# A Strassen-Winograd matmul with a gate, eight cores: three convolutions instead of two, taps made early, the first weight unit in halves, a shorter warm-up

## The chip, the cores and the metric

One Trainium2 chip, all 8 cores, one batch element on each; the cores exchange nothing. The metric is device time in microseconds (us) of the slowest core, lower is better.

## What is computed

```python
def _L0_cond_ref(x, adapter_ids, weight):
    w = weight[adapter_ids]                       # one 2048 x 2048 matrix of 16 per batch element
    return jnp.einsum('bsi,boi->bso', x, w)
def _L1_cond_ref(x, length, conv_w):              # T = 2048 columns, 512 rows, K = 5 taps
    mask = (jnp.arange(T)[None, :] < length[:, None]).astype(x.dtype)
    y = jnp.einsum('bet,bt->be', x, mask) / length.astype(x.dtype)[:, None]
    yc = lax.conv_general_dilated(y[:, None, :], conv_w, window_strides=(1,), padding=[(2, 2)], ...)[:, 0, :]
    return x * jax.nn.sigmoid(yc)[:, :, None]
x = x + _L0_cond_ref(x, itok_B_0_15, L0_cond_weight)      # x: (8, 512, 2048)
x = x + _L1_cond_ref(x, itok_B_9_3973, L1_cond_conv_w)
```

All is float32. Per core: a 512 x 2048 by 2048 x 2048 product plus its own input, then the sum of each row over the first `length` columns, a five-tap convolution of these 512 sums along the rows, a sigmoid, and a scaling of each row by 1 + gate.

## The kernel before, in words

**The product.** x + xW is x(I + W): the identity is added to the diagonal squares of the weight blocks (`add_ident`, L577). The output is computed as 2 x 2 blocks, for two `PAIRS` of column blocks (n = 0, 1; each pair has two chunks of 512 columns), with seven products in place of eight. `ORDER = (1, 2, 5, 3, 6, 7, 4)` numbers them; each is done for n = 0 and then for n = 1, in four units (v = 0 to 3). Operands are sums of blocks: of x, made on DVE by `sum_of_x` (S1 to S4, L569), and of the weights, which the gathers accumulate into `wblk` on the way (names T1 to T4). Each float32 operand is split into a rounded part, `hi`, made on ACT (`w_hi` L420, `x_hi` L411), and the rest, `lo`, made on DVE (`lo_w` L582, `lo_x` L592). A unit on PE (`product_unit`, L864) is then 8 matmuls of 128x512 with `hi` weights and 4 with `lo` weights. `ring_hi` and `ring_lo` hold five units; the last five that don't fit go to free x areas.

**The last product.** Product 4 is done by row tile: `tile_unit(n, 0, v)` for row tile 2 of the output, both n, then `tile_unit(n, 1, v)` for row tile 3. Row tiles 0 and 1 are complete before it.

**The gate.** Sums of a row tile are collected column chunk by column chunk in `part` (DVE: `sum_tile`, `sum_u3`, `sum_c21`), joined by `join_sums`, and a convolution (`convolve(k)`, L917, three matmuls with the band matrices) turns the sums into the gates of the tiles. A row near the lower edge of a tile needs sums of the next tile, so rows 96 to 127 (`LATE`) of a tile are opened with the next one. Convolution 0 opens tile 0 and the `EARLY` rows of tile 1; convolution 1 opens the `LATE` rows of tile 1, and tiles 2 and 3 whole. So that it need not wait for row tile 3, the part of its sums that product 4 brings is worked out another way: `sum_t4` (L647) takes masked sums of the weight operand T4, 8 for each n, on DVE; ACT and DVE split them in two; `sum_last_product` (L907) multiplies x by them in 16 small matmuls. The band matrices are made from the taps by `add_taps` (L687, L690), and the masks of `sum_u3` by `count_columns` (L656, L658). `prepare_lengths` (L674) is the first to need `length` and `taps`, which SP loads (L295, L296) after the last of x has landed.

**What sets the order.** Every engine runs a list written out by hand, in program order; semaphores tie them. GpSimd (POOL) issues all gathers of weights (L351: four units of the first block, 512 KB each; L335: pieces of 1 MB) and most loads of x (L342). SP, POOL and ACT issue the stores (L281).

**The start.** While the first data comes, PE runs a warm-up on a constant tile: `WARM` matmuls of 128x256 (L923) and four of 128x512 (L927), in float32, of which each shows in the trace as two passes. They end where `product(0, 1)` begins.

**The end.** PE's order is: row tile 2, then `tile_unit(0, 1, v)` with `sum_last_product` after v = 1 and `convolve(1)` after v = 2, then `tile_unit(1, 1, v)`. ACT (L447) and DVE (L669) scale parts listed in `ACT_PARTS` and `DVE_PARTS`, each followed by its store; DVE's last two parts, of 256 columns, wait for the last matmul.

Of the kernel before, what the change touches and what calls it, by code (L numbers as in the profile page):

```python
# [14 lines left out]
P = 128  # L15
# [6 lines left out]
KT = 8  # L22
# [32 lines left out]
S_MADE = [(s, q) for s in ("S1", "S2", "S4", "S3") for q in range(2)]  # L55
# [6 lines left out]
WARM = 14  # L62


def lora_gate_program(nc, x, adapter, length, weight, taps_in, out):
# [4 lines left out]
    units_table = weight.rearrange("a b p (u k) -> (a b p u) k", u=2)  # L70

# [22 lines left out]
    with ExitStack() as ctx:  # L94
# [18 lines left out]
        counted = sb("counted", [P, PAIRS, ROWS], BF16)  # L113
# [5 lines left out]
        unit_f = sb("unit_f", [P, UNITS])  # L119
        unit_at = sb("unit_at", [P, UNITS], I32)  # L120
# [6 lines left out]
        part = sb("part", [P, ST, 2 * CHUNKS])  # L127
        t4_sums = sb("t4_sums", [P, KT, PAIRS])
        t4_parts = sb("t4_parts", [P, KT, 2, PAIRS], F32R)
        sums = sb("sums", [P, ST + 2])  # L130
        gate = sb("gate", [P, 2, 3])
        gate1 = sb("gate1", [P, 2, 3])
# [10 lines left out]
        first_loaded = [sem(f"first_loaded{v}") for v in range(UNITS)]  # L143
# [87 lines left out]
        def wait_block(engine, n, name, v):  # L231

            if (n, name) == (0, "B11"):
                engine.wait_ge(first_loaded[v], 16)
            else:
                slot = SLOT[name]
                earlier = CHAIN[slot].index(name) - (n == 0 and slot == 0)
                engine.wait_ge(w_loaded[n][slot][v // 2], 16 * (earlier + 1))
# [15 lines left out]

        CONV_AT = [psum[:, V[1], 0, 0:2], psum[:, V[0], 0, 0:3]]
        T4_SUMS_AT = psum[:, V[0], 1, 0:CHUNKS]

        def chunks(first, last):
# [6 lines left out]
                     (1, 2, ALL, chunks(0, 0), True), (1, 2, ALL, chunks(1, 1), False),  # L265
                     (1, 1, LATE, chunks(0, 1), False), (1, 3, ALL, chunks(1, 1), False),
                     (1, 3, ALL, chunks(0, 0), True)]
        DVE_PARTS = [(1, 2, ALL, chunks(2, 2), True), (1, 2, ALL, chunks(3, 3), False),
                     (1, 1, LATE, chunks(2, 3), False), (1, 3, ALL, chunks(3, 3), False),
                     (1, 3, ALL, slice(2 * ROWS, 2 * ROWS + HALF), True),  # L270
                     (1, 3, ALL, slice(2 * ROWS + HALF, 3 * ROWS), True)]
# [15 lines left out]
        def _(sp):  # L287
# [6 lines left out]
            sp.wait_ge(x_loaded[A22][1], 16)  # L294
# [713 lines left out]
```

## Time and profile before

| what | value |
|---|---|
| runs shown | 178.29, 178.46, 203.72 us; median 178.46 us |
| the profiled execution | 179.19 us |
| span of its slowest core, from first to last instruction | 177.6 us |
| spans of all cores | 173.9 to 177.6 us |
| PE busy | 168.4 us, 95% of the span |
| DVE busy | 134.6 us, 76% |
| ACT busy | 88.2 us, 50% |

The slowest core of the profiled execution is core 4. Between its span and the time of the execution lie 1.6 us outside the program's instructions. Times within the profile are counted from the span's start.

### The profile page before, as it was taken

Reading aid. Unit: us, or ns where it says so; the run is one execution under the profiler, and the core shown is the slowest. Engines: PE = TensorE matmul, PEld = TensorE weight load, DVE = VectorE, ACT = ScalarE, POOL = GpSimd, SP = SyncE. Lnnn points to the kernel's source line nnn. Section 1 sums busy time; section 2 is a strip of 40 time slices with the busy share of each in tenths; the row PEclk is TensorE's granted clock in tenths of the full one; section 3 lists DMA queues with packets and bytes.
Section 4 is the critical chain, followed back from the end, with each engine's and each line's share of the span. In section 5 each row is a group of like instructions: output and inputs, shape, how many; then the busy total and the mean of one; then the engine's idle time right before and its main releaser. Section 6 shows DMA issues by size and latency. Waiting matters only on the chain.

```text
span 177.6 us, 2441 instructions; the slowest of 8 cores (173.9 to 177.6 us)
## 1 busy us (share of the span) xinstructions
PE 168.4 (95%) x736; PEld 138.2 (78%) x736; DVE 134.6 (76%) x198; ACT 88.2 (50%) x93; POOL 53.0 (30%) x50
## 2 busy tenths in 40 slices
PE   5999999999999999999999999999999999999940
PEld 4866888888888888888888888888888888889820
DVE  0209594693799489999998898999999999990510
ACT  3238462873664446768266486343349960001800
POOL 4778883542022603345332331230000000000400
PEclk9999999999999999999999999999999999999997
DMA  5899999999999999999999999999992074000596
GB/s 102 197 291 385 307 332 349 329 336 289 215 214 213 220 386 299 297 223 208 212 227 210 208 214 223 210 208 220 218 201 44 0 284 129 4 0 0 149 216 168
DMA packets 7213, 37.91 MB, mean 213 GB/s; under 512 B 1216, under 2 KB 1472, under 8 KB 3648
## 3 DMA queue, kind: packets, MB, share of 16 engines
q0 software_dynamic: 5456, 33.43, 75.2%
q1 hardware_dynamic: 1600, 4.20, 8.5%
q10 hardware_dynamic: 144, 0.13, 0.2%
q8 instruction: 6, 0.10, 0.2%
q14 instruction: 7, 0.06, 0.1%
HBM read 33.56 MB, written 4.19 MB: 213 GB/s over the span
## 4 chain that ended last, share of the span: by engine, by line
PE 95%; POOL 1%; DVE 0%; DVEq 0%; issue 0%; POOLq 0%
PE psum L864 86%; PE psum L923 5%; PE psum L927 2%; PE psum L907 1%; PE psum L917 1%; POOL column L325 0%; DVE x L669 0%; DVEq L94 0%; POOL band L323 0%; POOL piece_f L318 0%; POOL unit_f L320 0%; DVEq L854 0%; POOLq L972 0%
## 5 line engine op out<-in xcount | busy, mean ns | idle before, releaser
L864 PE MATMUL psum<-ring_hi,xs 128*128 128x512 f32 x408 | 101.8, 390 | 0.0
L864 PEld LDWEIGHTS psum<-ring_hi,xs 128*128 128x128 f32 x408 | 76.5, 188 | 16.3 <-issue 0.5
L420 ACT CAST ring_hi<-wblk 128x1024 fp32r<-128x1024 f32 x51 | 53.1, 1052 | 51.9 <-PE psum L864 28.2
L582 DVE TENSOR_TENSOR ring_lo<-wblk,ring_hi 128x1024 fp32r<-128x1024 f32 x51 | 61.6, 1222 | 10.0 <-ACT ring_hi L420 8.7
L335 POOL DMA_INDIRECT wblk<-weight,piece_at x26 | 41.8, 1606 | 62.9 <-DVE ring_lo L582 53.0
L864 PE MATMUL psum<-ring_lo,xs 128*128 128x512 f32 x204 | 55.0, 389 | 0.0
L864 PEld LDWEIGHTS psum<-ring_lo,xs 128*128 128x128 f32 x204 | 38.3, 188 | 7.9
L592 DVE TENSOR_TENSOR xs<-xs,xs 128x1024 fp32r<-128x1024 f32 x14 | 16.7, 1220 | 6.4 <-ACT xs L411 6.4
L411 ACT CAST xs<-xs 128x1024 fp32r<-128x1024 f32 x14 | 14.5, 1046 | 7.9 <-DMA xs<-x 6.5
L281 POOL DMA_DIRECT2D out<-x x3 | 1.9, 624 | 48.7 <-DVE x L669 48.5
L864 PE MATMUL psum<-xs 128*128 128x512 f32 x60 | 14.5, 393 | 0.0
L864 PEld LDWEIGHTS psum<-xs 128*128 128x128 f32 x60 | 11.1, 188 | 2.3
L569 DVE TENSOR_TENSOR xs<-xs,xs 128x1024 f32<-128x1024 f32 x8 | 9.7, 1219 | 3.5 <-DMA xs<-x 3.5
L923 PE MATMUL psum<-column 128*128 128x256 f32 x28 | 9.3, 512 | 2.2 <-POOL column L325 2.2
L647 DVE SCALAR_TENSOR_TENSOR junk<-column,len_rel,wblk 128x512 bf16<-128x512 f32 x16 | 11.3, 745 | 0.0
L923 PEld LDWEIGHTS psum<-column 128*128 128x128 f32 x28 | 7.4, 268 | 3.7 <-issue 2.2
L623 DVE SCALAR_TENSOR_TENSOR junk<-column,len_rel,x 128x512 bf16<-128x512 f32 x12 | 8.5, 746 | 0.0
L531 ACT CAST t_parts<-t_sums 128x16 fp32r<-128x16 f32 x1 | 0.2, 206 | 13.1 <-DVE junk L647 13.1
L447 ACT ACTIVATE x<-x,gate 128x512 f32<-128x512 f32 (+3 forms) x5 | 6.6, 1319 | 0.1
L577 DVE TENSOR_TENSOR wblk<-wblk,ident 128x256 f32<-128x256 f32 x14 | 5.3, 419 | 1.4 <-DMA wblk<-weight,piece_at 1.4
L669 DVE TENSOR_SCALAR x<-psum,gate 128x256 f32<-128x256 f32 (+1 forms) x3 | 1.6, 569 | 6.0 <-PE psum L864 3.9
L582 DVE TENSOR_TENSOR xs<-wblk,xs 128x1024 fp32r<-128x1024 f32 x5 | 6.0, 1219 | 0.0
(55 smaller groups left out, 61.1 us busy)
## 6 DMA issues: line engine op xcount, KB each, us to landing
xs<-x POOLq DMA_DIRECT2D x6, 512.0 KB, 18.6
xs<-x SPq DMA_DIRECT2D x2, 512.0 KB, 5.0
out<-x SPq DMA_DIRECT2D x1, 1024.0 KB, 4.1
out<-x SPq DMA_DIRECT2D x1, 768.0 KB, 4.3
out<-x SPq DMA_DIRECT2D x1, 512.0 KB, 4.0
out<-x POOLq DMA_DIRECT2D x1, 512.0 KB, 6.4
out<-x SPq DMA_DIRECT2D x2, 256.0 KB, 7.8
wblk<-weight,piece_at POOLq DMA_INDIRECT x26, 25.4
```

The costliest lines, as they stand in the source:

```text
L335: nc.gpsimd.indirect_dma_start(out=wblk[:, n, slot, half * PIECE:(half + 1) * PIECE], out_offset=None, in_=pieces_table, in_offset=bass.In ...
L411: nc.scalar.copy(xr_half(AREA[r][0], q), x_half(SOURCE[r], q)).then_inc(x_hi_ready, 1)
L420: nc.scalar.copy(hi_at(n, r, v), w_unit(n, OPERAND[r], v)).then_inc(hi_ready, 1)
L447: nc.scalar.mul(to, of, by).then_inc(scaled_act, 1)
L569: nc.vector.tensor_tensor(x_half(to, q), x_half(a, q), x_half(c, q), op).then_inc(s_made, 1)
L577: nc.vector.tensor_tensor(squares, squares, ident[:, None, :].to_broadcast([P, 2, P]), ALU.add).then_inc(ident_added, 1)
L582: nc.vector.tensor_tensor(lo_at(n, r, v), w_unit(n, OPERAND[r], v), hi_at(n, r, v).bitcast(F32), ALU.subtract).then_inc(lo_ready, 1)
L592: nc.vector.tensor_tensor(xr_half(AREA[r][1], q), x_half(SOURCE[r], q), xr_half(AREA[r][0], q).bitcast(F32), ALU.subtract).then_inc(x_lo_r ...
L623: nc.vector.scalar_tensor_tensor(out=next_junk(), in0=column[:, :], scalar=len_rel[:, m:m + 1], in1=of, op0=ALU.is_lt, op1=ALU.mult, accum ...
L647: nc.vector.scalar_tensor_tensor(out=next_junk(), in0=column[:, :], scalar=len_rel[:, 2 * n:2 * n + 1], in1=w_unit(n, "T4", k // 2)[:, k % ...
L864: mm = nc.tensor.matmul(psum[:, acc, h, :], xs[AREA[r][x_part]][:, rows], w[:, j * ROWS:(j + 1) * ROWS], start=first and j == 0, stop=last ...
L923: nc.tensor.matmul(psum[:, V[1], 0, :HALF], column[:, :P], column[:, :HALF], start=True, stop=True)
```

## The change

**Start.** `WARM` goes from 14 to 11. The first weight unit (n = 0, B11, v = 0) is gathered in two halves of 256 KB, unit 1 as before, and units 2 and 3 in one piece of 1 MB: four gathers as before. ACT rounds the first unit half by half, and PE runs the first unit as four matmuls on the first half, four on the second, and the four with `lo`. The copy of product 1 (called P1 in the change's name) into its second accumulator, `take_e1(0)`, stands on ACT before `x_hi(2, 0)` and no more behind `w_hi(0, 2, 0)`.

**Lengths and taps.** SP loads them as soon as the second piece of the first block has landed. `prepare_lengths` stands between the two `lo_x(2, q)`, the first two taps between the sums of x, and the other taps and the masks before product 5 of n = 1. S2 of the first x half is made before S1 of the second.

**End.** A third convolution. Convolution 1 follows the first unit of row tile 3 and opens the `LATE` rows of tile 1 and the `EARLY` rows of tile 2; it needs row tile 2 only. Convolution 2 follows the second unit of (n = 1, row tile 3) and opens the `LATE` rows of tile 2 and tile 3 whole. Row tile 3 of n = 0 is now summed from PSUM once done (`sum_c21(0, 1)`), so `sum_t4` is left for n = 1 only: 8 instead of 16. `sum_last_product` multiplies two columns instead of four.

```diff
-S_MADE = [(s, q) for s in ("S1", "S2", "S4", "S3") for q in range(2)]
+S_MADE = [("S1", 0), ("S2", 0), ("S1", 1), ("S2", 1), ("S4", 0), ("S4", 1), ("S3", 0), ("S3", 1)]
-WARM = 14
+WARM = 11
...
@@ sync
-            sp.wait_ge(x_loaded[A22][1], 16)
+            sp.wait_ge(w_loaded[0][0][1], 16)
             sp.dma_start(len_i[:, :], length).then_inc(consts_loaded, 16)
             sp.dma_start(taps[:, :], taps_in).then_inc(consts_loaded, 16)
...
             sp.wait_ge(scaled_act, 4)
-            store(sp, 2, ALL, chunks(0, 1))
+            store(sp, 2, EARLY, chunks(0, 1))
+            sp.wait_ge(scaled_dve, 2)
+            store(sp, 2, EARLY, chunks(2, 3))
             sp.wait_ge(scaled_act, 5)
             store(sp, 1, LATE, chunks(0, 1))
-            sp.wait_ge(scaled_act, 6)
-            store(sp, 3, ALL, chunks(1, 1))
+            sp.wait_ge(scaled_dve, 3)
+            store(sp, 1, LATE, chunks(2, 3))
             sp.wait_ge(scaled_act, 7)
-            store(sp, 3, ALL, chunks(0, 0))
-            sp.wait_ge(scaled_dve, 6)
+            store(sp, 3, ALL, chunks(0, 1))
+            sp.wait_ge(scaled_act, 9)
+            store(sp, 2, LATE, chunks(0, 1))
+            sp.wait_ge(scaled_dve, 8)
             store(sp, 3, ALL, slice(2 * ROWS + HALF, 3 * ROWS))
@@ scalar
-            w_hi(0, 1, 0)
+            act.wait_ge(first_half_loaded, 16)
+            nc.scalar.copy(hi_at(0, 1, 0)[:, :ROWS], w_unit(0, "B11", 0)[:, :ROWS]).then_inc(first_hi_ready, 1)
+            act.wait_ge(first_loaded[0], 16)
+            nc.scalar.copy(hi_at(0, 1, 0)[:, ROWS:], w_unit(0, "B11", 0)[:, ROWS:]).then_inc(hi_ready, 1)
...
+            open_gate(1)
+            for k in range(2, 5):
+                scale(k)
             act.wait_ge(t4_sum_ready, 1)
             act.wait_ge(parts_cleared, 1)
-            nc.scalar.copy(part[:, ST - 1, CHUNKS:], T4_SUMS_AT).then_inc(t4_sum_read, 1)
-            open_gate(1)
-            for k in range(2, 6):
+            nc.scalar.copy(part[:, ST - 1, CHUNKS + 1:], T4_SUMS_AT).then_inc(t4_sum_read, 1)
+            open_gate(2)
+            for k in range(5, 9):
                 scale(k)
@@ vector, the end
-            sum_c21(1)
-            dve.wait_ge(t4_sum_read, 1)
-            join_sums(slice(2, 4))
-            dve.wait_ge(gate_ready, 2)
-            for k in range(4):
+            sum_c21(1, 0)
+            join_sums(slice(2, 3))
+            dve.wait_ge(gate_ready, 2)
+            for k in range(3):
+                scale(k)
+            sum_c21(0, 1)
+            dve.wait_ge(t4_sum_read, 1)
+            join_sums(slice(3, 4))
+            dve.wait_ge(gate_ready, 3)
+            for k in range(3, 6):
                 scale(k)
             dve.wait_ge(unit_used, finished_last(1, 1))
-            scale(4)
-            scale(5)
+            scale(6)
+            scale(7)
@@ tensor, the end
             for v in range(UNITS):
                 tile_unit(0, 1, v)
+                if v == 0:
+                    convolve(1)
+                elif v == 1:
+                    sum_last_product()
+            for v in range(UNITS):
+                tile_unit(1, 1, v)
                 if v == 1:
-                    sum_last_product()
-                elif v == 2:
-                    convolve(1)
-            for v in range(UNITS):
-                tile_unit(1, 1, v)
+                    convolve(2)
```

GpSimd's list at the start, before: the names `unit_at` and `piece_at` are the gathers' row numbers, `xs_1` is a part of x.

```order
L320 IOTA unit_f 128x4
L323 IOTA band 128x128
L325 IOTA column 128x512
L328 IOTA x 128x128 x3
L351 DMA wblk<-weight,unit_at 128x1024 x4
L335 DMA wblk<-weight,piece_at 128x2048 x2
L342 DMA xs_1<-x 128x1024
```

The same stretch after:

```order
L331 IOTA half_f 128x2
L333 IOTA unit_f 128x1
L335 IOTA band 128x128
L337 IOTA column 128x512
L340 IOTA x 128x128 x3
L364 DMA wblk<-weight,half_at 128x512 x2
L368 DMA wblk<-weight,unit_at 128x1024
L347 DMA wblk<-weight,piece_at 128x2048 x3
L354 DMA xs_1<-x 128x1024
```

Both send four gathers for the first block; the third carries unit 1 where unit 2 stood, and the fourth carries units 2 and 3.

DVE's list from the last rest of product 1 to the first of product 2, before (`xs_1` is the x of product 2):

```order
L582 TENSOR_TENSOR ring_lo<-wblk,ring_hi 128x1024 x4
L592 TENSOR_TENSOR xs<-xs_1,xs 128x1024 x2
L577 TENSOR_TENSOR wblk<-wblk,ident 128x2x128 x2
L582 TENSOR_TENSOR ring_lo<-wblk,ring_hi 128x1024 x5
L569 TENSOR_TENSOR xs_5<-xs_2,xs_3 128x1024
```

And after:

```order
L600 TENSOR_TENSOR ring_lo<-wblk,ring_hi 128x1024 x4
L610 TENSOR_TENSOR xs<-xs_1,xs 128x1024
L696 MEMSET sums 128x6
L697 MEMSET part 128x28
L698 CAST len_f<-len_i 128x1
L700 TENSOR_SCALAR len_rel<-len_f 128x1 x4
L610 TENSOR_TENSOR xs<-xs_1,xs 128x1024
L595 TENSOR_TENSOR wblk<-wblk,ident 128x2x128 x2
L600 TENSOR_TENSOR ring_lo<-wblk,ring_hi 128x1024 x5
```

The wait for length and taps and seven small instructions now stand ahead of the second `lo_x(2, q)` and of the identity of product 2's weights.

PE's list from row tile 3 to the end, before (`t_parts` are the split sums of T4; a `tile_unit` is 6 matmuls of 128x512):

```order
L864 MATMUL psum<-xs 128x512 x12
L907 MATMUL psum<-t_parts,xs 128x4 x16
L864 MATMUL psum<-xs 128x512 x6
L917 MATMUL psum<-sums,band 128x3 x3
L864 MATMUL psum<-xs 128x512 x12
L864 MATMUL psum<-ring_hi,xs 128x512 x4
L864 MATMUL psum<-ring_lo,xs 128x512 x2
L864 MATMUL psum<-ring_hi,xs 128x512 x4
L864 MATMUL psum<-ring_lo,xs 128x512 x2
L864 MATMUL psum<-ring_hi,xs 128x512 x4
L864 MATMUL psum<-ring_lo,xs 128x512 x2
```

And after:

```order
L888 MATMUL psum<-xs 128x512 x6
L941 MATMUL psum<-sums,band 128x2 x3
L888 MATMUL psum<-xs 128x512 x6
L931 MATMUL psum<-t_parts,xs 128x2 x16
L888 MATMUL psum<-xs 128x512 x18
L888 MATMUL psum<-ring_hi,xs 128x512 x4
L888 MATMUL psum<-ring_lo,xs 128x512 x2
L941 MATMUL psum<-sums,band 128x2 x3
L888 MATMUL psum<-ring_hi,xs 128x512 x4
L888 MATMUL psum<-ring_lo,xs 128x512 x2
L888 MATMUL psum<-ring_hi,xs 128x512 x4
L888 MATMUL psum<-ring_lo,xs 128x512 x2
```

The second convolution moves ahead of two units, and the third stands two units before the end.

## Rows read from the trace of the kernel before

**Rows 1.** The page, first section: busy us (share of the span), instructions, by engine

```profile
PE 168.4 (95%) x736; PEld 138.2 (78%) x736; DVE 134.6 (76%) x198; ACT 88.2 (50%) x93; POOL 53.0 (30%) x50
```

**Rows 2.** Who waited for whom, PE: us in total, times, longest

```profile
PE psum L923 <- POOL column L325: 2.2, 1, 2.2
```

**Rows 3.** The chain that ended last, core 4: start us, us, what

```profile
159.84 1.68 PE psum L907 x16
...
163.03 0.56 PE psum L917 x6
163.59 6.96 PE psum L864 x30
```

**Rows 4.** Spans of the cores, and the mean granted clock of TensorE

```profile
core 2: 173.9 us, clock 0.998
core 3: 175.5 us, clock 1.000
core 4: 177.6 us, clock 0.994
core 5: 177.2 us, clock 0.988
```

**Rows 5.** Two stretches of core 4, of L923 alone: us, busy (passes), granted clock, DMA

```profile
2.20:6.20 4.00, 4.00 (x10) 3.19 (x11) 1.00 0.86 205
9.00:11.00 2.00, 2.00 (x11) 1.77 (x10) 1.00 0.98 244
```

**Rows 6.** Core 4 in order of time, the start: start us, us, engine, line, what

```profile
4.29 1.14 POOL L351 DMA_INDIRECT wblk<-weight,unit_at  x1 [1.68 <-DVE piece_at L697]
11.80 2.24 ACT L420 CAST ring_hi<-wblk 128x1024 fp32r<-128x1024 f32 x2 [4.57 <-DMA wblk<-weight,unit_at]
14.38 2.41 PE L864 MATMUL psum<-ring_hi,xs 128*128 128x512 f32 x8
16.43 1.06 ACT L420 CAST ring_hi<-wblk 128x1024 fp32r<-128x1024 f32 x1 [0.25 <-DMA wblk<-weight,unit_at]
```

**Rows 7.** Core 5 in order of time, the start

```profile
13.14 1.04 ACT L420 CAST ring_hi<-wblk 128x1024 fp32r<-128x1024 f32 x1 [4.34 <-DMA wblk<-weight,unit_at]
18.05 1.05 ACT L420 CAST ring_hi<-wblk 128x1024 fp32r<-128x1024 f32 x1 [0.25 <-DMA wblk<-weight,unit_at]
14.33 2.09 PE L864 MATMUL psum<-ring_hi,xs 128*128 128x512 f32 x8 [0.76 <-ACT ring_hi L420]
19.89 0.39 PE L864 MATMUL psum<-ring_hi,xs 128*128 128x512 f32 x1
```

**Rows 8.** Core 4 in order of time, around the start of product 2

```profile
29.89 1.23 DVE L592 TENSOR_TENSOR xs<-xs,xs 128x1024 fp32r<-128x1024 f32 x1 [2.61 <-ACT xs L411]
31.54 1.05 ACT L420 CAST ring_hi<-wblk 128x1024 fp32r<-128x1024 f32 x1 [1.75 <-DVE wblk L577]
36.59 1.98 PE L864 MATMUL psum<-ring_hi,xs 128*128 128x512 f32 x8
```

**Rows 9.** The taps' load (L296); the page's x loads by POOL, and GB/s by slices

```profile
DMA to landing us min/median/max: 14.4/14.4/14.4
xs<-x POOLq DMA_DIRECT2D x6, 512.0 KB, 18.6
...
GB/s 102 197 291 385 307 332 349 329 336 289 215 214 213 220 386 299 297 223 208 212 227 210 208 214 223 210 208 220 218 201 44 0 284 129 4 0 0 149 216 168
```

**Rows 10.** The last DVE instructions in order of time, cores 4, 5 and 2

```profile
170.65 0.88 DVE L669 TENSOR_SCALAR x<-psum,gate 128x256 f32<-128x256 f32 x2 [3.94 <-PE psum L864]
170.29 0.88 DVE L669 TENSOR_SCALAR x<-psum,gate 128x256 f32<-128x256 f32 x2 [3.93 <-PE psum L864]
169.47 0.88 DVE L669 TENSOR_SCALAR x<-psum,gate 128x256 f32<-128x256 f32 x2 [3.93 <-PE psum L864]
```

**Rows 11.** Stretches of the last stores, core 4, then core 2; the last column is GB/s

```profile
166.00:176.30 10.30, 4.54 (x21) 3.42 (x19) 1.56 (x4) 2.02 (x3) 1.86 (x3) 0.97 1.00 227
165.00:173.00 8.00, 4.36 (x20) 3.28 (x18) 1.38 (x4) 1.84 (x3) 1.76 (x3) 1.00 0.91 294
```

More of the change, by code:

```diff
@@ L236, in wait_block @@
                 slot = SLOT[name]
-                earlier = CHAIN[slot].index(name) - (n == 0 and slot == 0)
+                earlier = CHAIN[slot].index(name) - (n == 0 and slot == 0 and v < 2)
                 engine.wait_ge(w_loaded[n][slot][v // 2], 16 * (earlier + 1))
@@ L459, in _ @@
                 w_hi(1, 1, v)
+            take_e1(0)
             x_hi(2, 0)
             x_hi(2, 1)
-            w_hi(0, 2, 0)
-            take_e1(0)
-            for v in range(1, UNITS):
+            for v in range(UNITS):
                 w_hi(0, 2, v)
@@ L657, in count_columns @@
                                               ALU.is_lt))
-                chain(nc.vector.scalar_tensor_tensor(
-                    out=counted[:, n, :], in0=column[:, :], scalar=len_rel[:, 2 * n:2 * n + 1],
-                    in1=in_c22[:, n, :], op0=ALU.is_lt, op1=ALU.subtract))
+                if n == 1:
+                    chain(nc.vector.scalar_tensor_tensor(
+                        out=counted[:, :], in0=column[:, :], scalar=len_rel[:, 2:3],
+                        in1=in_c22[:, 1, :], op0=ALU.is_lt, op1=ALU.subtract))
             def join_sums(tiles):
@@ L714, in _ @@
             lo_x(2, 0)
+            prepare_lengths()
             lo_x(2, 1)
@@ L734, in _ @@
                 lo_w(0, 5, v)
-            prepare_lengths()
-            add_taps(range(1))
+            add_taps(range(2, TAPS))
+            for n in range(PAIRS):
+                count_columns(n)
             lo_w(1, 5, 0)
@@ L781, in _ @@
             lo_w(0, 6, 2)
-            add_taps(range(1, 3))
             lo_w(0, 6, 3)
@@ L785, in _ @@
             lo_x(7, 1)
-            lo_w(1, 6, 0)
-            add_taps(range(3, TAPS))
-            lo_w(1, 6, 1)
-            count_columns(0)
-            lo_w(1, 6, 2)
-            count_columns(1)
-            lo_w(1, 6, 3)
+            for v in range(UNITS):
+                lo_w(1, 6, v)
             lo_x(4, 0)
@@ L916, in convolve @@
                 for i, shift in enumerate((1, 0, 2)):
-                    mm = nc.tensor.matmul(CONV_AT[k], band[:, i, :], sums[:, k + shift:2 * k + shift + 2], start=i == 0,
+                    mm = nc.tensor.matmul(CONV_AT[k], band[:, i, :], sums[:, k + shift:k + shift + 2], start=i == 0,
                                           stop=i == 2, skip_group_check=True)
@@ L927, in _ @@
                     nc.tensor.matmul(psum[:, acc, h, :], column[:, :P], column[:, :], start=True, stop=True)
-            product(0, 1)
+            for j in range(2):
+                pe.wait_ge(*((first_hi_ready, 1), (hi_ready, 1))[j])
+                for x_part in range(2):
+                    if j == 0 and x_part == 1:
+                        wait_x_lo(pe, 1, 0)
+                    for h in range(2):
+                        nc.tensor.matmul(psum[:, U[0], h, :], xs[AREA[1][x_part]][:, j * HALF + h * P:j * HALF + (h + 1) * P],
+                                         hi_at(0, 1, 0)[:, j * ROWS:(j + 1) * ROWS], start=j == 0 and x_part == 0,
+                                         stop=False, skip_group_check=True)
+            wait_lo(pe, 0, 1, 0)
+            for h in range(2):
+                mm = matmuls(0, 1, 0, h, U[0], 0, lo_at(0, 1, 0))
+            mm.then_inc(unit_used, 1)
+            for v in range(1, UNITS):
+                product_unit(0, 1, v)
             product(1, 1)
```

151 lines of the change are left out of this document (82 added, 69 removed).

## The prediction

> **What bounds the kernel now.** I read the page first, then PE's waits, the chain, and after these the two ends of the span, core by core. The page shows PE busy 168.4 of 177.6 us [rows 1], and PE's only wait of any length in the whole span is the 2.2 us before its first warm-up matmul [rows 2]. The reader is to see in the last rows of the chain [rows 3] that it is PE's own work, without an entry of another engine, up to 170.6 (163.59 + 6.96). So nothing that makes DVE, ACT or a transfer cheaper in the middle can move the time; only three things can: what PE executes, when its real work starts, and what follows its last matmul. The first product starts at 14.38 [rows 6], so 156.2 us of work follow, and behind them lie 177.6 - 170.6 = 7.0 us of tail. The spans of the cores differ by 3.7 us [rows 4], mostly in that tail: on core 2 the last scaling starts at 169.47 and the span ends at 173.9, 4.4 us later; on core 4 it is 170.65 and 177.6 [rows 4, 10]. The time is the slowest core's, so a gain has to reach all of cores 3, 4 and 5.
>
> **The start.** Three matmuls of the warm-up go, which are six passes. What a pass costs depends on the clock: 10 passes in 4.00 us early on, 11 in 2.00 us between 9 and 11 us, both counts with one cut off at an edge [rows 5]. That is about 0.43 and 0.21 us, a factor of two, so the engine ran at its 1.2 GHz level first and at 2.4 GHz later, after it had been busy for some us (the granted clock column says 1.00 for both, so here the passes tell it). The passes removed are the last six before L927, so they count 0.21: 1.3 us off, and the warm-up of core 4 ends at 14.38 - 1.3 = 13.1. Were they still at the low level they would be worth 2.6; that is the upper bound.
>
> Is there data at 13.1? On core 4 the first unit was rounded from 11.80 [rows 6]. Its first half can be no later than the whole, and rounding 512 columns takes about half of 1.05: ready by 12.4. The second half is issued in the slot of unit 1, which ACT rounded right behind unit 0, from 13.0, without a wait (the row has both): ready by 13.6, wanted at 13.1 + 1.0 = 14.1. The fourth gather is issued where unit 3 was and lands at 16.4 or a little later, as it brings units 2 and 3 at once; rounded by 17.5, wanted two units of 2.8 us after 13.1, at 18.7. So core 4 gets the whole 1.3. The Trainium skill, "DMA: Bandwidth & Descriptors", section "Anatomy of one DMA", gives a fixed 2.0 us plus bytes over 436 GB/s; by it the half would land 0.6 us before the whole unit. No row here shows a landing that fast: the first unit took 7.5 us from its issue (4.29 to 11.80, [rows 6]).
>
> Core 5 is not so well off. It already waited for data (0.76 us idle before 14.33), its unit 2 began at 19.89, and unit 3 was only there at 18.05 [rows 7]. With both units in one gather, unit 2 has to wait for that landing: 18.05 + 1.05 = 19.1, so the gain is 19.9 - 19.1 = 0.8, and if unit 1 in the third slot is a bit late, less. I take 0.7 for core 5, and bound it by 0 and 1.3, and treat core 3 alike.
>
> **The middle.** Moving `take_e1(0)` puts a 1.0 us copy earlier on ACT and gains nothing, as PE doesn't wait for it. Eight of the sixteen masked sums of T4 go, and taps and masks move to an emptier stretch; but DVE never held PE, so this counts 0. The moves can only cost. The one that can is the wait for lengths and taps, now ahead of the second `lo_x(2, q)` [rows 8]. Behind it on DVE stand that `lo_x` (29.89), the identity of product 2's weights, and through them ACT's first rounding for product 2 (31.54, ready at 32.6) and PE at 36.59: 4.0 us to spare, 2.7 once PE is 1.3 earlier. From the `lo_x` to the end of the rounding it is 2.7 us. SP sends the loads when the fourth gather lands, some 16.4 to 18, plus 0.4 for the issue of the second. In the trace the taps took 14.4 us to land [rows 9]; at worst that makes 31.2 to 32.8. Seven small instructions (some 1.3 us, an estimate from hops of about 0.2 each) and these 2.7 make 4.0 us more, 35.2 to 36.8, against PE's 36.59 - 1.3 = 35.3. So 0 to 1.5 us. The slices of 4.4 us show 215 GB/s at 45 us, where it ran, and 307 to 349 between 18 and 31 [rows 9], so the load should be quicker than 14.4, and I take 0.
>
> **The end, PE.** A third convolution adds six passes, 0.56 us [rows 3]. `sum_last_product` with two columns for four keeps its 16 matmuls at 0.105 us each, 1.68 us; they are far too short for columns to matter, so 0. Do the convolutions make PE wait? Convolution 1 needs the sum of row tile 2 of n = 1, which DVE starts when that tile is done, and one unit (1.36 us) later PE wants it. The masked sum is 0.75, its read-out 0.08, the joining 0.17, with hops between them about 1.2. It just fits; bound 0 to 0.2, I take 0. Convolution 2 comes two units (2.7 us) after the last sum can start: no wait. PE's work changes by -1.3 + 0.6 on core 4.
>
> **The end, the tail.** After the last gate opened, 2.36 MB were left to store (tiles 2 and 3 of 1.05 MB, 32 rows of tile 1 with 0.26). The store stretches show the DMA full: 227 GB/s over 10.3 us on core 4, 294 GB/s over 8.0 us on core 2 [rows 11]. So the tail was set by bytes, and the different rates make the different spans. Now 1.05 MB of it leave some 8 us earlier, behind convolution 1, and are out before the rest begins. The rest is 1.31 MB: 4.5 us at 294 GB/s, 5.8 at 227. When can it begin? Convolution 2 ends 2.7 us before PE does, the gate takes 0.7 more, a scaling and an issue some 1.6: about 0.4 us before PE's end. So the flow ends 4.1 to 5.4 us after PE, and the span 0.9 to 1.3 after that: a tail of 5.0 to 6.7 by this, and 4.4 as floor, which core 2 shows with a last store that nobody held up. I take 5.6, between 4.4 and 6.7. That is 1.4 off the 7.0 of core 4, with 0.3 and 2.6 as ends, and 1.3 off on core 5, whose tail was 177.2 - 170.3 = 6.9.
>
> **The sum.** Core 4: 177.6 - 1.3 + 0.6 - 1.4 = 175.5. Core 5: 177.2 - 0.7 + 0.6 - 1.3 = 175.8. Core 3, which I give no gain in the tail as it is one of the short spans: 175.5 - 0.7 + 0.6 = 175.4. The slowest falls from 177.6 to 175.8, by 1.8. The profiled execution took 179.19, 1.6 above its span and 0.7 above the median of 178.46. From the median: 178.46 - 1.8 = 176.7.
>
> **The rivals.** (a) *Bytes are not the tail.* If the last store's own way takes as long as it does on core 4 whatever else is queued, the tail stays 7.0 and the start alone counts: 1.3 - 0.6 on core 4, 0.1 on core 5, whose span becomes the slowest: 178.46 - 0.5 = 178.0. For it: the tail's rates differ by core for no reason that the rows give. Against it: the stretch is full of transfers until 1.3 us before the end.
> (b) *Both ends pay in full.* Data is early on all cores (1.3), and every tail drops to the 4.4 floor: 177.6 - 1.3 + 0.6 - 2.6 = 174.3 on core 4, core 3 at 174.8, from the median 178.46 - 2.8 = 175.7, and with the upper bound of the warm-up 174.4. Against it: 1.31 MB would have to flow at 350 GB/s.
> (c) *The taps stall DVE: slower.* If the taps take as long to land as the x loads that POOL queues, 18.6 us [rows 9], or more, they are there at 16.8 + 18.6 = 35.4, and the first rounding of product 2 is ready at 39.4, for a PE that wants it at 35.3: a stall of 4.1 us, and 178.46 - 1.8 + 4.1 = 180.8. It decides from a landing at 31.3, and makes the kernel slower than before from one at 33.1. Against it: SP's queue is not POOL's, and its small loads took 14.4 in a busier time.
> (d) *The clock falls back.* PE starts on half a unit and may pause twice for data. The warm-up of core 4 took six us to get to the upper level; a fall at its end would cost 2 to 3 us, and the result is 178.7 to 179.7. Against it: core 5 idled 0.76 us before its first product and ran it at full rate, 8 matmuls in 2.09 us [rows 7]. The Trainium skill, "TensorE: Matmul & The Clock Gate", section "HAM oscillation", says that a matmul stretch which waits for its DMA can find its clock halved afterwards; by that rule a pause much longer than 0.76 us would bring this case about, and no row here has one.
>
> **How the numbers follow.** The forecast has 0.60, (a) 0.17, (b) 0.15, (c) 0.04, (d) 0.04. About 2%, 3.6 us, is what a measurement of this kernel can tell from no change: faster than that means below 174.9, which is the better part of (b) and a tail of the forecast, 0.12; slower means above 182.0, only the worst of (c), 0.03; the rest, 0.85, lies within. The range goes from 175.1, inside (b), to 178.5, which takes in (a).
>
> **What would show it.** Right: the first product about 1.3 us earlier on core 4 and under 1 us earlier where the landings were late; PE without a wait from there to its end; three convolutions of 0.56 us in PE's chain; two separate bursts of stores, and 5 to 6 us from the last matmul to the span's end.
>
> Wrong: a DVE wait for `taps_sb` that reaches PE near 35 us; a tail near 7 with only 1.3 MB behind it; a tail near 4.4 on all cores; first matmuls of the product at 0.43 us each.

## The result, and the profile after

The changed kernel is slower by half a per cent: median 179.46 us against 178.46, ratio 1.0046 with a 95% interval of 1.0023 to 1.0068 (19 runs each). One run of each kernel lies near 204 us, in a slower state of the chip, and such runs are left out of every ratio and mean here. I had forecast 176.7, a gain of 1%. The profiled execution took 180.41 us, on a slowest core (core 0) with a span of 178.8; it is the slowest of the other eighteen.

PE's busy time has not changed, and DVE's has fallen. From the page after:

```profile
PE 168.3 (94%) x736; PEld 137.3 (77%) x736; DVE 130.4 (73%) x187; ACT 89.6 (50%) x98; POOL 50.9 (28%) x50
...
GB/s 94 181 279 324 312 313 356 305 278 312 241 216 209 216 290 332 312 262 214 218 211 214 220 207 218 218 207 218 216 209 132 139 229 44 0 4 228 6 196 98
```

The last five slices of 4.5 us read 4, 228, 6, 196, 98 GB/s: one burst of stores, then nothing, then the second burst. Before they read 0, 0, 149, 216, 168 [rows 9]. So the change did what it says; the queues stand idle in between.

The chain after, core 0: start us, us, what. It is no longer all PE:

```profile
14.68 17.23 DMA xs<-x
...
31.98 1.06 ACT xs L426
...
33.14 0.48 DVE xs L610
...
34.28 0.43 DVE wblk L595
...
34.79 1.06 ACT ring_hi L435
...
35.98 100.92 PE psum L888 x444
136.90 0.56 PE psum L941 x6
137.47 20.53 PE psum L888 x90
158.00 0.05 issue
158.04 0.80 PE psum L941 x6
...
160.34 1.68 PE psum L931 x16
162.01 5.56 PE psum L888 x24
167.57 0.56 PE psum L941 x6
168.13 2.86 PE psum L888 x12
```

Up to 35.98 us it runs through the landing of x's second half for product 2 (the last load of A12), its two roundings, the identity and the first rounded weights; only then is it PE. The row at 158.00 is new as well. DVE joins the sum that convolution 1 needs from 157.74 to 157.90, and PE, which is through with its unit at about 157.83, starts the convolution at 158.04; it takes 0.80 instead of 0.56.

Spans and starts by core. The slowest core is another one now, so I compare means over eight cores, which I read from each core's order of time (first product, DVE's last scaling at PE's end, span's end). "Stall" is how much later than 22.2 us after the first product the second one starts; the 22.2 is core 4 before, 36.59 - 14.38 [rows 6, 8]:

| mean of 8 cores, us | before | after | change |
|---|---|---|---|
| first product starts | 14.2 | 12.7 | -1.5 |
| stall up to product 2 | 0.0 | 0.8 | +0.8 |
| the rest of PE's work, to DVE's last scaling | 134.0 | 135.1 | +1.1 |
| tail, from there to the span's end | 5.7 | 6.3 | +0.6 |
| span | 176.2 | 177.2 | +1.0 |

The record has the spans of all cores for the timed executions too. Their mean is 176.8 us for the changed kernel, and 175.7 to 175.8 for the kernel before in the three later series that have them: +1.1, much as in the two profiles, of which each lies some 0.4 above the mean of its kernel.

After, core 4 in order of time at the start, PE and then ACT. Cores 4 and 7 had the largest stalls (2.0 and 2.1), and most of it arises here:

```profile
12.64 2.39 PE L960 MATMUL psum<-ring_hi,xs 128*128 128x512 f32 x8
14.87 1.07 PE L888 MATMUL psum<-ring_lo,xs 128*128 128x512 f32 x4
16.81 2.09 PE L888 MATMUL psum<-ring_hi,xs 128*128 128x512 f32 x8 [0.87 <-ACT ring_hi L435]
18.73 1.08 PE L888 MATMUL psum<-ring_lo,xs 128*128 128x512 f32 x4
20.28 0.93 PE L888 MATMUL psum<-ring_hi,xs 128*128 128x512 f32 x3 [0.47 <-ACT ring_hi L435]
...
15.62 1.04 ACT L435 CAST ring_hi<-wblk 128x1024 fp32r<-128x1024 f32 x1 [3.05 <-DMA wblk<-weight,unit_at]
16.57 1.05 ACT L426 CAST xs<-xs 128x1024 fp32r<-128x1024 f32 x1
19.09 2.00 ACT L435 CAST ring_hi<-wblk 128x1024 fp32r<-128x1024 f32 x2 [1.48 <-DMA wblk<-weight,piece_at]
```

The first half unit is there in time, but unit 1, third in POOL's list now, and the piece with units 2 and 3 are not. The product starts 1.7 us earlier than on core 4 before, and by unit 2 it is level again (20.28 here, 20.27 before). So 1.7 of core 4's 2.0 us are lost before unit 2.

The store stretches, core 0 after, and core 6 after with the shortest span; the last column is GB/s:

```profile
161.00:165.40 4.40, 4.40 (x26) 3.81 (x26) 0.75 (x2) 1.12 (x2) 0.00 (x0) 1.00 0.81 231
165.40:171.00 5.60, 5.58 (x28) 4.40 (x26) 2.26 (x6) 2.56 (x6) 0.64 (x1) 1.00 0.02 6
171.00:177.00 6.00, 0.00 (x0) 0.00 (x0) 0.88 (x2) 0.40 (x1) 0.55 (x1) 0.86 0.98 218
...
169.80:174.20 4.40, 0.00 (x0) 0.00 (x0) 0.88 (x2) 0.41 (x1) 0.55 (x1) 0.92 0.94 293
```

Against [rows 11]: the rates are nearly those of before (218 to 293 GB/s; 227 to 294 there). What is new is that 1.31 MB begin to flow only when PE ends (DVE's last scaling starts at 171.09 on core 0), where 2.36 MB had begun 4.6 us ahead of it. The tails differ by core: 5.6 to 7.7 us, and the two longest, 7.7 and 7.6, are those of cores 0 and 1, the slowest two. On core 0 the last 1.8 us of it come after 177, when next to nothing flows any more.

### The profile page after: what moved, and what is told of

Same layout as the page of the kernel before. It is cut to its first block, busy times and chain, and to the rows that moved or that the text cites. A ratio compares the mean times of both kernels' runs of the same rounds, so it can differ in the third digit from the quotient of the medians.

```text
span 178.8 us, 2426 instructions; the slowest of 8 cores (175.6 to 178.8 us)
## 1 busy us (share of the span) xinstructions
PE 168.3 (94%) x736; PEld 137.3 (77%) x736; DVE 130.4 (73%) x187; ACT 89.6 (50%) x98; POOL 50.9 (28%) x50
## 4 chain that ended last, share of the span: by engine, by line
PE 75%; DMA 11%; POOL 4%; issue 3%; ACT 1%; DVE 1%; DVEq 0%; ACTq 0%; POOLq 0%
PE psum L888 73%; DMA xs<-x 10%; POOL wblk L347 2%; DMA adapter_i<-adapter 1%; PE psum L941 1%; PE psum L931 1%; POOL wblk L368 1%; POOL wblk L364 1%; ACT xs L426 1%; ACT ring_hi L435 1%; POOL xs L354 0%; DVE x L691 0%; DVE xs L610 0%; DVE wblk L595 0%; DVEq L95 0%
## 5 line engine op out<-in xcount | busy, mean ns | idle before, releaser
L888 PE MATMUL psum<-ring_hi,xs 128*128 128x512 f32 x400 | 99.7, 390 | 0.4 <-ACT ring_hi L435 0.3
L888 PEld LDWEIGHTS psum<-ring_hi,xs 128*128 128x128 f32 x400 | 74.8, 188 | 16.5 <-issue 1.2
L435 ACT CAST ring_hi<-wblk 128x1024 fp32r<-128x1024 f32 x50 | 51.5, 1052 | 46.7 <-PE psum L888 22.3
L347 POOL DMA_INDIRECT wblk<-weight,piece_at x27 | 41.0, 1517 | 61.7 <-DVE ring_lo L600 48.4
L288 POOL DMA_DIRECT2D out<-x x2 | 1.2, 598 | 55.8 <-DVE x L691 55.2
L888 PE MATMUL psum<-xs 128*128 128x512 f32 x60 | 14.4, 392 | 0.0
L947 PE MATMUL psum<-column 128*128 128x256 f32 x22 | 7.8, 539 | 2.2 <-POOL column L337 2.2
L947 PEld LDWEIGHTS psum<-column 128*128 128x128 f32 x22 | 6.1, 284 | 3.6 <-issue 2.2
L462 ACT ACTIVATE x<-x,gate 128x2048 f32<-128x2048 f32 (+5 forms) x6 | 7.3, 1214 | 0.1
L641 DVE SCALAR_TENSOR_TENSOR junk<-column,len_rel,psum 128x512 bf16<-128x512 f32 x3 | 2.2, 745 | 6.2 <-PE psum L888 6.2
L668 DVE SCALAR_TENSOR_TENSOR junk<-column,len_rel,wblk 128x512 bf16<-128x512 f32 x8 | 5.8, 747 | 0.0
```

Source lines behind the costliest of these rows:

```text
L347: nc.gpsimd.indirect_dma_start(out=wblk[:, n, slot, half * PIECE:(half + 1) * PIECE], out_offset=None, in_=pieces_table, in_offset=bass.In ...
L435: nc.scalar.copy(hi_at(n, r, v), w_unit(n, OPERAND[r], v)).then_inc(hi_ready, 1)
L462: nc.scalar.mul(to, of, by).then_inc(scaled_act, 1)
L641: nc.vector.scalar_tensor_tensor(out=next_junk(), in0=column[:, :], scalar=len_rel[:, m:m + 1], in1=of, op0=ALU.is_lt, op1=ALU.mult, accum ...
L668: nc.vector.scalar_tensor_tensor(out=next_junk(), in0=column[:, :], scalar=len_rel[:, 2:3], in1=w_unit(1, "T4", k // 2)[:, k % 2 * ROWS:(k ...
L888: mm = nc.tensor.matmul(psum[:, acc, h, :], xs[AREA[r][x_part]][:, rows], w[:, j * ROWS:(j + 1) * ROWS], start=first and j == 0, stop=last ...
```

## The experiments

My theory from the profile was this. A: the end costs PE about 1 us and gains nothing in the tail, and the start loses half of its gain in the stall at product 2. The rival B: the end is neutral and the start alone is at fault. C: the two small loads, now among the gathers, delay x. Twelve kernels ran. "Ratio" is to the kernel before on the same chip, with its 95% interval. Starts, waits, landings and tails are each from one profiled execution; where "timed spans" are named, they are the mean over the eight cores and all timed executions of the kernel.

**1. The end taken back** (e1_end_back): new start and early taps, the end as before.

```diff
-            for v in range(UNITS):
-                tile_unit(0, 1, v)
-                if v == 0:
-                    convolve(1)
-                elif v == 1:
-                    sum_last_product()
...
+            for v in range(UNITS):
+                tile_unit(0, 1, v)
+                if v == 1:
+                    sum_last_product()
+                elif v == 2:
+                    convolve(1)
```

> The changed start and the early taps, with the end of before (two convolutions, 16 sums of T4). Theory A (the end costs PE 1.05 us and gains nothing in the tail; the start gains 1.4 us but half of it is lost in a stall at product 2, which waits for the second half of x's block A12): first product near 12.6 us, PE end about 1 us earlier than in the changed kernel, tail as before (mean 5.7 us), ratio to before 0.995 to 0.999. Rival B (the end is neutral, the start alone costs): ratio as the changed kernel, 1.004 or above. In both, product 2 starts 0.5 to 2 us later than 22.2 us after the first product on several cores.

Measured: 177.40 us, ratio 0.9930 [0.9906, 0.9954]. Mean first product 12.5, PE from there to its end 156.9, tail 5.4, span 174.8; timed spans 174.6, against 175.7 before. B falls: without the end, the rest is a gain, and more of one than A expected. The stall was still there on three cores (1.1 to 2.3 us).

**2. The start taken back** (e2_start_back).

```diff
-WARM = 11
+WARM = 14
...
-            for j, loaded in enumerate((first_half_loaded, first_loaded[0])):
+            for v in range(UNITS):
```

> The start of before (WARM 14, four units, take_e1 late) with the early taps and three convolutions. Theory A: first product at 14.2 to 14.8 as before, no stall of PE in product 2 beyond 0.3 us, 1.05 us more from product 2 to PE's end than before (135.1 instead of 134.06), tail longer by 0.5 us in the mean: ratio to before 1.006 to 1.010. Rival B (the end is neutral): ratio 0.998 to 1.002. Rival C (the early loads delay x's landing): ACT's rounding of the second x half of product 2 starts 0.9 us later than before (30.8 in the mean instead of 29.9).

Measured: 216.92 us, ratio 1.216, and it tells nothing of the start. I had left SP's wait for the second piece of the first block in place, but with the old start no such piece is gathered: that slot is first filled by T1, much later. Who waited for whom, core 4:

```profile
DVE sums L684 <- DMA taps_sb<-taps: 38.4, 1, 38.4
...
PE psum L871 <- ACT psum L429: 35.7, 1, 35.7
```

What it does show is the mechanism of my rival (c): a late landing of the taps holds DVE at `prepare_lengths`, and nearly all of it reaches PE (38.4 and 35.7 us). It shows that of (d) too: from 72 to 74 us, right after PE's idle time, the granted clock was 0.50, the 1.2 GHz level, and the first eight matmuls took 3.75 us instead of 1.98. Experiment 5 replaces it.

**3. The shorter warm-up alone** (e3_warm_only): `WARM` 14 to 11, nothing else.

> Before with WARM 11 instead of 14 and nothing else. Theory A: the first product starts 1.3 us earlier on cores whose data is there and 0.3 on the others; the chain of x's second half (29.9 in the mean, then 3.9 us to the first weights of product 2, 33.8) is just in time for a PE that wants them at 35.3, late by up to 0.3 on the slowest core: ratio 0.993 to 0.997. If landings and not the warm-up set the start on the slowest core: ratio 0.998 to 1.000.

Measured: 178.21 us, ratio 0.9987 [0.9967, 1.0006]. In the profile the first product starts 1.0 us earlier in the mean (13.2); three cores start at 12.5 to 12.8 without a wait, and five wait 0.5 to 1.5 us for their first unit. The slowest core is one that waits. The time says almost nothing, as the second case of the expectation had it. But it is the time of the slowest core: the timed spans fell by 0.9 us (174.8 against 175.7). So the shorter warm-up pays in the mean even without earlier data, and hardly on the core that ends last.

**4. Lengths and taps late** (e4_taps_late): the changed kernel with them back after the last load of x.

```diff
-            sp.wait_ge(w_loaded[0][0][1], 16)
+            sp.wait_ge(x_loaded[A22][1], 16)
...
-            prepare_lengths()
             lo_x(2, 1)
...
-            add_taps(range(2, TAPS))
+            prepare_lengths()
+            add_taps(range(TAPS))
             for n in range(PAIRS):
                 count_columns(n)
```

> The changed kernel with the length and taps loads, prepare_lengths and all of the taps back in their late places. Rival C (256 tiny descriptors of the two loads among the gathers delay x): the second x half of product 2 is rounded from 30.0 to 30.8 in the mean instead of 31.7, the stall at product 2 shrinks to under 0.3 us, and the ratio to before falls from 1.0046 to 1.000 or below. Theory A (x lands late because POOL issues it later by 0.8 us, whatever the loads do): still 31.4 or later, the stall stays 0.8 in the mean, ratio 1.003 to 1.006.

Measured: 183.68 us, ratio 1.0265 [1.0224, 1.0305]. Two things. The second x half of product 2 was rounded at 29.9 in the mean, against 31.7, and the stall at product 2 was gone (0.0): for this step, C is borne out. And the time rose by 4 us for another reason, that I had not priced: all the taps and masks at once, between 60 and 69 us. On core 0, DVE, then PE, then the stretch from 72 to 75 us:

```profile
68.85 0.75 DVE L680 SCALAR_TENSOR_TENSOR counted<-column,len_rel,in_c 128x512 bf16<-128x512 f32 x1
69.77 1.22 DVE L600 TENSOR_TENSOR ring_lo<-wblk,ring_hi 128x1024 fp32r<-128x1024 f32 x1 [0.17 <-DVE counted L680]
...
71.14 1.63 PE L887 MATMUL psum<-ring_lo,xs 128*128 128x512 f32 x4 [1.99 <-DVE ring_lo L600]
72.57 3.14 PE L887 MATMUL psum<-ring_hi,xs 128*128 128x512 f32 x8
...
72.00:75.00 3.00, 3.00 (x8) 2.35 (x8) 3.00 (x4) 2.33 (x3) 1.43 (x1) 0.50 0.96 289
```

PE waits 1.7 to 3.8 us for a `lo` unit of DVE, on every core, 2.6 in the mean. The rest of the 4 us is the clock. On the six cores whose wait was 2.0 us or more, the granted clock (third column from the right) read 0.50, the 1.2 GHz level, for about 3 us, and beyond the wait they lost another 1.4 to 1.8 us; on the two that waited 1.7 us it stayed at 1.00, and they lost 0.2. "DVE never held PE" is true of the kernel before, and no property of DVE.

**5. The end alone** (e5_end_only): before with the new end; start and loads as before.

> Before with the new end alone: three convolutions, 8 sums of T4, the stores in two bursts; start, length and taps loads as before. Theory A (the end by itself costs): from the first product to PE's end 157.3 us in the mean instead of 156.2, the tail 6.2 instead of 5.7, ratio to before 1.007 to 1.010. Rival B (the end is neutral and the losses come from the start): 156.8 and 5.7, ratio 1.000 to 1.003. Rival C2 (the end gains what was predicted in the tail): 1.4 us less tail, ratio 0.995.

Measured: 180.24 us, ratio 1.0113 [1.0078, 1.0148]. PE from the first product to its end 157.2 us in the mean (156.2 before), tail 6.3 (5.7). A is borne out in both terms, and C2, my forecast, is not. (The first product happened to start 0.5 us earlier in this profile than in that of before.) The timed spans rose by 1.8 us, from 175.7 to 177.5. Multiplied with experiment 1, 0.9930 x 1.0113 = 1.0042: the two halves of the change make up the measured 1.0046.

**6. The start alone** (e6_start_only): no early loads and taps, old end.

> Before with the new start alone (WARM 11, the first unit in halves, units 2 and 3 in one gather, take_e1 earlier); lengths and taps loaded and used where before did. Theory (the two small loads among the gathers delay x): ACT rounds the second x half of product 2 near 29.9 us in the mean, against 31.0 to 31.7 with the early loads; product 2 starts 22.2 us after the first product on nearly all cores; mean span 1.5 us below before, ratio 0.988 to 0.992. Rival (POOL's later issue of x, not the loads): rounded at 31 or later and a stall of 0.6 us in the mean, ratio 0.993 as with the early loads.

Measured: 178.70 us, ratio 1.0001 [0.9970, 1.0032]. Neither case. x was rounded at 30.5 and the stall was 0.3 in the mean, so the start itself came through better than with the early loads, and yet nothing was left of it, in the timed spans either (175.6 against 175.7). It was lost at another place. Core 4, PE and then DVE, in order of time:

```profile
146.69 2.88 PE L881 MATMUL psum<-xs 128*128 128x512 f32 x12
150.93 1.62 PE L881 MATMUL psum<-xs 128*128 128x512 f32 x6 [1.36 <-DVE x L618]
...
149.45 1.22 DVE L618 TENSOR_TENSOR x<-x,psum 128x1024 f32<-128x1024 f32 x1
```

PE waits for DVE to take product 7 off its accumulator (`take_off_e7(1)`) before the row tile of n = 1 may be overwritten; on six of eight cores, 0.2 to 1.7 us, 0.9 in the mean of all eight. In the kernel before the same instruction ended at 150.8 in the mean and PE came to it some half a microsecond later. That was all the margin. DVE's stretch from 97 to 152 us, core 4, of the kernel before, of this kernel, of experiment 1 and of the changed kernel:

```profile
97.00:152.00 55.00, 52.86 (x82) 1.00 0.78 177
```

```profile
97.00:152.00 55.00, 53.15 (x82) 1.00 0.84 188
```

```profile
97.00:152.00 55.00, 50.30 (x76) 1.00 0.84 188
```

```profile
97.00:152.00 55.00, 47.67 (x68) 1.00 0.87 196
```

A DVE that is busy 53.15 of 55 us cannot make up for anything that came late before. Moving the taps and masks to the time before 70 us (experiment 1) frees 2.9 us there, dropping eight sums as well (the changed kernel) 5.5, and the wait is gone in all kernels that do so, but for one of 0.2 us on one core of experiment 8.

What came late was probably x. Experiment 3 has the same list on DVE, PE started 1.0 us earlier there, x was rounded at 29.2 in the mean, and the take-off ended at 149.7 without making PE wait. Here x was rounded 1.3 us later and the take-off ended at 151.0, 1.3 later. These are two profiles set side by side, and the one of experiment 3 is its fastest execution; no run changed the landing of x alone.

**7. x's second half later in the lists** (e7_after_reorder): the changed kernel, with units 0 and 1 of product 2 ahead of it on ACT and DVE.

```diff
             x_hi(2, 0)
+            w_hi(0, 2, 0)
+            w_hi(0, 2, 1)
             x_hi(2, 1)
-            for v in range(UNITS):
-                w_hi(0, 2, v)
+            w_hi(0, 2, 2)
+            w_hi(0, 2, 3)
```

> The changed kernel with one order changed: ACT and DVE do units 0 and 1 of product 2 ahead of the second half of its x, which PE needs only at unit 2. If the stall at product 2 is the in-order wait behind that x half, it is gone on every core (product 2 starts 22.2 us after the first product unless the first units themselves waited for data), though x lands as late as in the changed kernel: 0.5 to 0.8 us off the mean span, ratio 1.000 to 1.002. If it is the arrival of the weights, nothing changes: ratio 1.0046.

Measured: 179.20 us, ratio 1.0043 [1.0020, 1.0066]. In the profile the stall at product 2 was gone on seven cores; on the eighth it was 1.4 us, of which 1.07 came from a gather. PE ended 0.8 us earlier than in the changed kernel (170.0). The time did not follow: 1.0043 against 1.0046, and the timed spans are 176.6 against 176.8. So the in-order wait was real in the profiles, but in the timed runs it is worth some 0.2 us and not 0.8.

**8. The same order in two other kernels** (e8_start_reorder, e11_end_back_reorder).

> The new start alone with the same change of order. If start-only has no stall at product 2 left, it equals start-only: 0.988 to 0.992. If some cores still stall there, it is 0.002 to 0.004 better.

> The best so far (new start, early taps, old end; 0.993) with units 0 and 1 of product 2 done ahead of its second x half. The stall of up to 1 us at product 2 goes where x was the cause: PE from the first product to its end 156.3 to 156.6 us in the mean instead of 156.9, ratio to before 0.989 to 0.992. If DVE's margin at the take-off of product 7 (0.5 us in the kernel before) is used up again by an earlier PE: a PE wait near 150 us and 0.993.

Measured: 178.88 us, ratio 1.0003 [0.9975, 1.0032], and 177.65 us, 0.9939 [0.9913, 0.9964]. Against 1.0001 and 0.9930 without it: no gain in either, nor in the timed spans (175.8 and 174.7, against 175.6 and 174.6). In the first, PE waited 0.5 to 1.5 us at the take-off of product 7 on seven cores, so what is won at product 2 is lost there. Of e11's cores, four had first lost 0.2 to 0.9 us waiting for the gathers before 20 us.

**9. Fewer bytes, two ways.** First the changed kernel without most of its second burst (e9_after_last_stores_only), then before without tile 2's stores (e10_before_no_tile2_store).

```diff
-            sp.wait_ge(scaled_act, 7)
-            store(sp, 3, ALL, chunks(0, 1))
-            sp.wait_ge(scaled_act, 9)
-            store(sp, 2, LATE, chunks(0, 1))
...
-            pool.wait_ge(scaled_dve, 4)
-            store(pool, 3, ALL, chunks(3, 3), stored_pool)
-            pool.wait_ge(scaled_dve, 6)
-            store(pool, 2, LATE, chunks(2, 3), stored_pool)
```

```diff
-            sp.wait_ge(scaled_act, 4)
-            store(sp, 2, ALL, chunks(0, 1))
...
-            pool.wait_ge(scaled_dve, 2)
-            store(pool, 2, ALL, chunks(2, 3), stored_pool)
```

> The changed kernel without four stores of its second burst (columns 0 to 1023 and 1536 to 2047 of tile 3, and rows 96 to 127 of tile 2; those rows of the output stay unwritten), so that only the last two of 128 KB each are left behind the first burst. If the tail is set by bytes queued behind the third gate: from DVE's last scaling to the span's end 4.0 us or less in the mean instead of 6.3. If it is the last store's own latency: 5.5 us or more. PE's end is unchanged either way.

> Before without the two stores of tile 2 (1.05 MB of the 2.36 MB behind the second gate; tile 2 of the output stays unwritten): the bytes that the change sends earlier, taken away altogether, with the gate as early as before. If the tail is set by how long before PE's end the gate opens, and not only by the bytes: 4.0 us or less in the mean against 5.7 before and 6.3 in the changed kernel, which has the same bytes left but opens its gate 4 us later. If bytes hardly matter: 5.0 to 5.7.

Measured, in two executions each: mean tails of 3.8 and 3.9 us (176.93 and 176.60 us). DVE's first scaling behind the last gate and its last, on core 2 of e10, whose span is 173.7, and then its first on core 0 of the changed kernel:

```profile
163.57 0.75 DVE L665 TENSOR_SCALAR x<-psum,gate 128x512 f32<-128x512 f32 x1 [2.09 <-ACT gate L438]
...
169.95 0.87 DVE L665 TENSOR_SCALAR x<-psum,gate 128x256 f32<-128x256 f32 x2 [3.93 <-PE psum L860]
...
168.80 0.49 DVE L691 TENSOR_SCALAR x<-x,gate 128x512 f32<-128x512 f32 x1 [2.69 <-ACT gate L457]
```

By DVE's first scaling behind it, the last gate opens 6.4 us ahead of the last scaling in both kernels with the old end, and 2.3 in both with the new one, on every core. So four kernels show both terms apart:

| kernel | MB behind the last gate | gate ahead of the last scaling, us | mean tail, us |
|---|---|---|---|
| before | 2.36 | 6.4 | 5.7 |
| e10, before without tile 2 | 1.31 | 6.4 | 3.9 |
| changed | 1.31 | 2.3 | 6.3 |
| e9, changed without most of the second burst | 0.26 | 2.3 | 3.8 |

This settles the tail. With either gate it falls to 3.8 or 3.9 us when the bytes go, so that much is the last store's own way (3.4 to 4.3 on single cores). The rest is bytes that have not left when PE ends, and both matter for them: how many there are, and how early the gate opens. With the same 1.31 MB, the later gate costs 2.4 us of tail, and that is more than the 1.8 that a megabyte less had saved.

**10. The small loads first** (e12_end_back_loads_first): experiment 1 with lengths and taps sent right behind the adapter's number.

```diff
             sp.dma_start(adapter_i[:, :], adapter).then_inc(adapter_loaded, 16)
+            sp.dma_start(len_i[:, :], length).then_inc(consts_loaded, 16)
+            sp.dma_start(taps[:, :], taps_in).then_inc(consts_loaded, 16)
             load_x(A11, 0)
             load_x(A11, 1)
-            sp.wait_ge(w_loaded[0][0][1], 16)
```

> The best so far with SP's loads of length and taps sent right behind the adapter's, before x, instead of among the gathers. If these 256 small descriptors delay x in the queues: ACT rounds the second x half of product 2 at 30.0 to 30.4 in the mean instead of 31.0 to 31.7, ratio 0.989 to 0.992. If they don't matter: 31 again and 0.993. In both the first x half lands up to 1 us later, hidden by the warm-up.

Measured: 177.55 us, ratio 0.9944 [0.9922, 0.9966]. x was rounded at 30.3 instead of 31.0 in the mean, and PE ran from its first product to its end in 156.2 us on every core, without a stall. But the first product started at 13.3 instead of 12.5, as the first unit landed later, and one took what the other gave.

**The best kernel** is experiment 1: the new start and the early taps, with the old end, 0.993 of before and 0.988 of the changed kernel (177.40 to 178.38 and, through before, 0.9930 / 1.0046). Its variants e11 and e12, at 0.9939 and 0.9944, cannot be told from it.

## Why the prediction was wrong

**The tail, "1.4 off the 7.0": the step that failed.** Two errors in it. I had the last gate at the right time, the bytes right (1.31 MB) and the rates nearly (218 to 293 GB/s, against 227 and 294), and got a tail of 5.0 to 6.7, mean 5.85; measured 6.3, as the bytes began to flow when PE ended and not 0.4 us before. But I compared it with core 4's 7.0, the longest tail of eight, taken from one execution. The mean before was 5.7. By my own working the tail did not shrink. And I took 5.6, below the middle of what I had worked out, to leave room for a floor of 4.4, which with 1.31 MB behind the gate needs the gate of the old end (3.9 in e10). The term measured +0.6, not -1.4, or -1.3 on core 5, which set the sum. This alone turns 176.7 into 178.6. On cores 0 and 1 the tail was 7.7 and 7.6, which is the sign that I had named for being wrong, a tail near 7 with only 1.3 MB behind it. The second error: I counted the bytes that leave earlier as a gain, without asking what the old end had used the same time for. It sent 2.36 MB while PE still worked; the new one leaves the queues idle for 5.6 us.

**PE's end, "+0.6": mis-sized.** It was +1.05. The third convolution is 0.56 as said. Convolution 1 takes 0.80: its first weights are loaded only 0.03 us ahead of its first matmul, at 158.01, where those of the last convolution are loaded 0.23 ahead, under other matmuls (167.18 and 167.41, core 0). The wait for its sum is 0.2, the end of the range of 0 to 0.2 of which I took 0. The end alone, PE and tail, I had at -0.8; experiment 5 measured +2.0 us (0.0113 x 178.6), and +1.8 in the timed spans. Of this 0.9 and 0.6 stand in the profile; the other 0.3 I can't place.

**The start, 1.3 and 0.7: right in size, wrong in what it rests on.** The first product came 1.5 us earlier, and start and early taps together bring 1.25 us (0.0070 x 178.4). I had bounded core 5's gain by its late fourth gather, and that place was right (cores 4 and 7 after). But "so core 4 gets the whole 1.3" was not: its unit 1 made PE wait 0.87 and its fourth gather 0.47. I had given the wait for the first rounding of product 2 a spare of 2.7 us, and let x land as before; it landed later. The profiles, each a mean over eight cores, go like this: x was rounded at 29.2 to 29.9 in five kernels with the old gathers, at 29.9 to 30.5 in three with the new ones, and at 30.7 to 31.7 in three that had the small loads among them as well. Why it is later is not shown: in the profile of the changed kernel POOL issues it 0.8 us later, but in experiment 6 only 0.4, as in experiment 3, which has the old gathers. With PE 1.5 us earlier, it stalled product 2 in the profiles.

**The middle, "DVE never held PE, so this counts 0": wrong.** A PE that starts earlier uses up margins which an average of 76% busy does not show. The margin was half a microsecond at 151 us. The early taps are what makes the whole new start pay: 1.0001 without, 0.9930 with them. As the changed kernel has them, the number was not hurt, but the reason was not seen.

**The rivals.** (c), the taps' stall: no, they landed after 10.0 to 11.8 us and DVE did not wait for them; experiment 2 shows its price when they don't. (d), the clock: not in the changed kernel. Its granted clock was 1.00 from 12 to 168 us on every core, and after pauses of up to 1.7 us in experiments 6, 7 and 10 matmuls ran at the same 0.23 us a piece. That the measured 179.46 lies in the 178.7 to 179.7 of (d) is chance. The mechanism itself exists: experiments 4 and 2 show it after waits of 2.0 us and more. (a), where the tail stays, gives 178.0, and with "+0.6" in its place 178.6, but its reason is refuted: with fewer bytes behind the gate the tail was 3.8.

**What stays open.** Experiments 7 and 8 take the stall at product 2 away in the profile and gain 0.2 us at most in the timed spans; I don't know what takes its place. Nor is it shown why the slowest core gains less than the mean when only the warm-up is shortened. Convolution 1 one unit later, which should spare its wait, was not tried.

## What to carry to other kernels

Where a tail is transfers, ask how many bytes will be left when the compute ends, which depends on when the last gate opens as much as on the bytes behind it, and take the tail of before from all cores, not from the slowest. When the bound engine is to start earlier, look for the smallest margin of every engine that feeds it, at each place where it takes something over; an engine that is busy 96% of one stretch (52.86 of 55 us) is next, whatever its share of the span. Test the parts of a change apart: here one half gained 0.7%, the other lost 1.1%.

## What the runs showed of the hardware

Two loads of 0.5 and 2.5 KB in rows of 4 and 20 bytes took 8.4 and 10.0 us to land among the gathers (after, core 0), 9.9 and 14.4 when sent at 45 us (before, core 4; the second in [rows 9]), and 1.9 to 3.0 and 2.6 to 3.3 right at the start (experiment 10). The 1.31 MB behind the last gate left at 218 to 293 GB/s a core with all eight cores storing. With only 0.26 MB left behind the gate, 3.8 us in the mean pass from the last scaling to the span's end (experiment 9). TensorE's granted clock stayed at 1.00 after waits of up to 1.7 us; after waits of 2.0 to 3.8 us (six cores of experiment 4) and of 34 to 36 us (experiment 2) it read 0.50 for some microseconds of matmuls, and eight of them took up to 3.75 us instead of 1.98.
